# Linear attention on one core: two groups of score transposes stand ahead of the third projection in TensorE's order

### What is the reference?

```python
q = short_conv(x @ Wq, conv_wq)      # 4 taps along the tokens, then silu
k = short_conv(x @ Wk, conv_wk)
v = short_conv(x @ Wv, conv_wv)
beta = sigmoid(x @ Wb)
g = -exp(A_log) * softplus(x @ Wa + dt_bias)
q, k = l2norm(q) * dk ** -0.5, l2norm(k)

def _step(S, xs):                    # for every token
    qt, kt, vt, gt, bt = xs
    S = S * exp(gt)
    pred = einsum('bhk,bhkv->bhv', kt, S)
    delta = (vt - pred) * bt
    S = S + einsum('bhk,bhv->bhkv', kt, delta)
    return S, einsum('bhk,bhkv->bhv', qt, S)

o = o * rsqrt(mean(o * o, -1) + EPS) * norm_weight * silu(x @ Wg)
x = x + o @ Wo
```

### What does the change do?

In TensorE's list of a round the first two calls of `turn_low` move up. They stood behind job 3, with the first and second part of the quarter inverses ahead of them. They now stand directly behind `quarter_part`, ahead of job 2. Nothing else changes; the third call stays where it is, and so do the lists of the other engines.

```diff
                     run(s, pair_inverses, 1)
                     run(s, quarter_part)
+                    run(m, turn_low, 0)
+                    run(m, turn_low, 1)
                     run(c, job, 2)
                     run(s, quarter_inverses, 0)
                     run(c, job, 3)
-                    run(m, turn_low, 0)
                     run(s, quarter_inverses, 1)
-                    run(m, turn_low, 1)
                     run(d, turn_out, 1)
                     last(s, pairs.hidden_main, pe, 0)
                     run(s, half_part, 0)
```

### What does the profiler show before the change?

One profiled execution on the slowest core, in us unless ns is written; L12 is line 12 of the kernel. 1 busy time (PEld: TensorE's weight loads), 2 busy tenths in 40 slices (PEclk: granted clock), 3 DMA queues, 4 the chain that ended last, 5 costly groups with the idle time before them and its releaser, 6 DMA issues. The chain is left out here.

```text
span 1160.4 us, 26495 instructions
## 1 busy us (share of the span) xinstructions
PE 1098.4 (95%) x9990; PEld 937.1 (81%) x9990; DVE 829.4 (71%) x2423; ACT 628.2 (54%) x1607; POOL 209.6 (18%) x246
## 2 busy tenths in 40 slices
PE   6999999999999998999999999959889999998898
PEld 4898899889988998788888889846667777777687
DVE  5777467656765785867776775798998798877454
ACT  5644444444544453544434443457877877766552
POOL 0422222222222221441000000031022102220110
PEclk9999999999999999999999999978899999997899
DMA  9200000000000000201000000011000001100323
GB/s 310 89 6 2 1 1 1 1 1 1 1 1 1 1 1 22 80 1 29 1 1 1 1 1 1 32 60 32 3 34 33 25 10 34 33 2 2 103 69 105
DMA packets 26701, 32.90 MB, mean 28 GB/s; under 512 B 4960, under 2 KB 21968, under 8 KB 26576
## 3 DMA queue, kind: packets, MB, share of 16 engines
q1 hardware_dynamic: 26576, 31.22, 8.6%
HBM read 29.04 MB, written 2.17 MB: 27 GB/s over the span
## 5 line engine op out<-in xcount | busy, mean ns | idle before, releaser
L333 DVE TENSOR_TENSOR a_ps<-a_ps,causal 128x256 f32<-128x256 f32 x128 | 54.6, 427 | 92.8 <-PE a_ps L642 92.8
L1547 PE MATMUL b_ps<-ln_high,b_high 128*128 128x512 f32 x256 | 101.2, 395 | 1.1 <-ACT gate_up_raw L1462 1.1
L692 PE MATMUL a_ps<-a_wo_high,a_oT 128*128 128x256 f32 x512 | 101.2, 282 | 0.1
L1547 PE MATMUL b_ps<-ln_low,b_high 128*128 128x512 f32 x256 | 100.4, 392 | 0.0
L1547 PE MATMUL b_ps<-ln_high,b_low 128*128 128x512 f32 x256 | 100.1, 391 | 0.0
L316 POOL TENSOR_TENSOR a_probs<-a_probs,a_inv 128x256 f32<-128x256 f32 x64 | 40.1, 627 | 330.0 <-DVE a_inv L353 330.0
L1581 PE MATMUL b_ps<-b_wd_high,b_mid 128*128 128x256 f32 x512 | 96.4, 283 | 0.0
L508 ACT CAST a_oT<-a_ps 128x512 fp32r<-128x512 f32 x64 | 37.5, 586 | 107.2 <-PE a_ps L670 107.2
L494 ACT ACTIVATE a_probs<-a_ps,a_negmax 128x128 f32<-128x128 f32 x128 | 47.1, 368 | 89.2 <-DVE a_negmax L339 76.5
L1462 ACT ACTIVATE gate_up_raw<-b_ps 128x512 f32<-128x512 f32 x64 | 37.5, 598 | 95.7 <-PE b_ps L1547 95.6
L1347 DVE TENSOR_TENSOR gate_up_raw<-gate_up_raw,b_ps 128x512 f32<-128x512 f32 x64 | 42.9, 685 | 61.9 <-ACT gate_up_raw L1462 31.9
(11 more groups left out here) (434 smaller groups left out, 3010.0 us busy)
## 6 DMA issues: line engine op xcount, KB each, us to landing
gate_up_raw<-a_scratch SPq DMA_DIRECT2D x8, 768.0 KB, 3.7
gate_up_raw<-in_D_main SPq DMA_DIRECT2D x8, 304.5 KB
x<-in_hidden SPq DMA_DIRECT2D x4, 512.0 KB, 10.7
a_raw<-in_A_q SPq DMA_DIRECT2D x4, 512.0 KB, 7.6
gate_up_raw<-in_A_o SPq DMA_DIRECT2D x1, 2048.0 KB, 13.9
gate_up_raw<-in_B_g SPq DMA_DIRECT2D x1, 2048.0 KB, 12.3
gate_up_raw<-in_B_u SPq DMA_DIRECT2D x1, 2048.0 KB, 8.4
out<-x SPq DMA_DIRECT2D x8, 256.0 KB, 3.1
```

The costliest lines, as they stand in the source:

```text
L333: nc.vector.tensor_tensor(diagonals, diagonals, r.causal[:].rearrange("p (o k) -> p o k", o=1).to_broadcast([P, 2, P]), ALU.add).then_inc( ...
L692: mm = nc.tensor.matmul(ps[:, out_bank(job), 0:HID], opart, wpart, start=(k == 0 and j == 0), stop=(k == QUARTER - 1 and j == len(passes) ...
L1547: mm = nc.tensor.matmul(ps[:, bank, :], wpart, xpart, start=(j == 0), stop=(j == len(passes) - 1))
```

### How fast was the old version?

| what | value |
|---|---|
| median of 3 timed runs | 1165.02 us (1163.21 to 1169.12) |
| span of the profiled execution | 1160.4 us |
| time of the profiled execution by the clock of the runs | not given; its span stands for it |
| mean granted TensorE clock over the span | 0.965 |
| TensorE busy | 1098.4 us, 95% of the span |
| VectorE busy | 829.4 us, 71% |
| ScalarE busy | 628.2 us, 54% |
| GpSimd busy | 209.6 us, 18% |

### What was expected?

The prediction took TensorE, nearly always busy where the change acts, as the bound. It summed 4 us from the filled hole and 3 us from the clock to 7 us, from 1165 to 1158 us, range 1150 to 1166 us.

### Faster or slower?

The edit cost 0.68% of the run time.

Over seven runs each, the changed kernel takes 1174.08 us (1172.51 to 1179.99) against 1165.02 us (1163.09 to 1169.12) before. The ratio is 1.0068, with an interval of 1.0044 to 1.0093. The profiled execution took 1179.99 us, with a span of 1178.1 us.

A forecast was written before the change was run, and what follows sets the result against it.

The forecast's parts named there:

- The hole ahead of the third projection is filled: TensorE's wait ahead of the third projection, 4.3 us over four steady batches, would be filled by two groups of transposes.
- The same time falls out behind the projections, 4 us, and ScalarE passes it on: Behind the projections about 1.0 us in each of four batches, 4 us, would fall out; ScalarE would pass it on.
- A third of the clock's 10 us comes back, 3 us: With the hole filled, about a third of some 10 us lost to TensorE's low clock behind it returns, 3 us.
- The rival: Later projections three and four delay ScalarE, clock falls elsewhere: 1.2 us for six batches each, 1172 us; over 0.5% slower: 0.08.

### Why was the prediction wrong?

**The main cause.** The two groups of transposes already filled a hole. At their old place TensorE worked on them while ScalarE scaled the projections and copied the quarter inverses, which the half step (the step of the inversion from 64 to 128, line 3057) waits for. With them moved, TensorE's idle time is not less, it stands in another place: 1.25 to 1.3 us ahead of the half step in each of the steady rounds 3 to 6, and 1.8 us in round 1. Behind it the granted clock falls to the lower of its two levels (1.2 instead of 2.4 GHz), on the dense work that follows. In round 2 the loss is largest: 345 matmuls took 17 us at a clock of 0.50 where 349 had taken 11 us at 1.00, and from half step to half step rounds 1 to 2 took 48.8 us instead of 41.4. The mean clock went from 0.964 to 0.956, some 19 us more at the low level, which can cost 9.7 us at most (5 to 6 us by a straight line through the runs of the kernel before), and the time from 1165.0 to 1174.1 us. With the same transposes done in both places, the new and the old, the time was 1164.6 us, 0.9% under that of the changed kernel, and the clock 0.970, although every round had 1.2 us more to do. The transposes at the old places are all that this kernel does more than the changed one, and none of its steady rounds has a wait of over 0.4 us ahead of the half step. So it is shown that the loss comes from the emptied place and goes with the clock. How the 9.1 us split between the clock and the waits themselves is not shown. Why the clock stayed low for 17 us in round 2 is open: the stretch starts behind a wait of 1.33 us for VectorE (ahead of 854.95) that the kernel before has too (ahead of 847.10), at a clock of 1.00 on either side.

**"The hole ahead of the third projection is filled": right.** That wait fell from 4.3 us to 0.3 us over the steady rounds.

**"The same time falls out behind the projections, 4 us, and ScalarE passes it on": wrong, and the step that failed.** The idle time did not fall out, it came back as 5.1 us of waits ahead of the half step. ScalarE's waits for the projections were read as a sign that it would follow TensorE. They were 1.44, 0.48, 0.79 and 1.43 us long in the four steady rounds, and stood where projections ran at the low clock. Without them ScalarE has its own chain, from the masked scores to the copy for the half step, and it is 7.58 us long in every steady round. Before the change the half step started 8.63 to 10.11 us behind the scores. In the round with 8.63 us the two projections took 1.63 and 1.88 us instead of 1.13; at full clock TensorE would have been there after some 7.4 us (an estimate, 8.63 less 1.25), ahead of ScalarE. So what was to be had was the slow clock's, not the order's. Over the four rounds the half step did come 7.1 us sooner behind the scores (30.3 us in all instead of 37.4), but from there to the next scores the slow clock now cost more than that, 129.0 us instead of 118.9, and the rounds took 159.4 us instead of 156.3. (Counted from corner step to corner step, line 3067, four rounds take 155.3 us before and after; but that count ends behind the fourth slow stretch of the kernel before, 1012 to 1019 us, and ahead of the fourth one after the change, 1035 to 1042.)

**"A third of the clock's 10 us comes back, 3 us": wrong in sign.** The hole was closed in one place and opened in another, a little larger, so the clock fell as before in steady rounds; and in the early ones it fell for longer. From 855 to 872 us it was 0.50 where it had been 1.00. With the new order in rounds 0 to 2 alone the kernel took 0.55% longer, with that same stretch; from round 3 on alone, 0.23%.

**The place of the slow stretch counts.** Before, it lay on projections ahead of a point at which TensorE would have waited for ScalarE anyway, so part of it was hidden. After, it lies behind the half step, where TensorE is nearly always busy. A steady round with some 7 us at the low level took 39.4 to 39.6 us before and 39.6 to 40.1 us after, against 37 us where both holes were filled. This is read from single profiles; no run tests it by itself.

**The rival.** The way to 1172 us was named as later projections that delay ScalarE, with the clock falling elsewhere, at 1.2 us for each of six batches. The time was near, but by luck, as its price was put on the later projections. The first half was wrong: ScalarE does not wait for these projections in the changed kernel, in one steady round it is busy until 993.65 us while the last of them ends by 992.8. The second half, with a chance far too low, was what happened.

**Short holes and the clock.** In the profiles of the kernel before, the changed one and the one with both places filled, a slow stretch stands behind nearly every hole of 0.85 to 1.7 us in the steady rounds, and none in three rounds without such holes. The Trainium skill, "TensorE: Matmul & The Clock Gate", section "A second HAM failure mode: psum-queue depth-cycling", tells of a kernel in which short idle times of TensorE between groups of matmuls make the clock swing between its two levels. The traces here agree. They also show exceptions: with the new order from round 3 on alone, TensorE sat idle for 1.10 us ahead of 949.58, and the clock was 1.00 from 949 to 957 us; and in an early round of the kernel before it was 1.00 from 830 to 866 us with TensorE busy for only 29.0 of the 36 us and holes of up to 1.33 us.

### What carries over to other kernels?

Before an instruction is moved into a hole, ask what its old place was hiding: follow the next wait behind it to the engine that releases it, and add up that engine's own chain at full clock. If the chain is as long as the present distance, the move only carries the hole along. Where TensorE's clock falls behind nearly every hole, a hole ahead of dense TensorE work can be worse than the same hole ahead of a stretch that waits for another engine. Even work that nobody needs can pay for itself by filling one: here transposes done a second time brought the time 0.9% under that of the changed kernel, though not for certain under that of the kernel before (ratio 0.9978, interval 0.9952 to 1.0003).

### What did the runs show of the hardware?

- A hole of 1.2 to 1.3 us in otherwise dense TensorE work can be enough for the clock to fall: in the changed kernel it was 0.62 from 915 to 924 us, around the half step that had waited 1.29 us. The length of a hole alone does not settle it: one of 1.33 us ahead of 847.10 in the kernel before had 1.00 from 847 to 858 us behind it, and one of 1.10 us ahead of 949.58, with the new order from round 3 on alone, 1.00 from 949 to 957 us. In the kernel with the transposes in both places the clock stayed at 1.00 over three whole rounds in which TensorE was busy for 35.9 to 36.1 of 37 us.
- The low level can last while TensorE is busy: 17 us at 0.50 with a busy time of 17.00 us, in a stretch of small matmuls (32x32), scores and transposes. With the new order in rounds 0 to 2 alone, the same stretch stood behind one with 13.8 us busy of 17 that had run at 1.00. The kernel before passed the same instructions at 1.00. It is not the only long one: in round 7 the clock was 0.57 from 1047 to 1063 us in the kernel before (11.9 us busy of 16), and 0.50 from 1052 to 1068 us with the transposes in both places (15.3 us busy of 16).
- Cutting the hole ahead of the half step from 1.3 to 0.4 us by putting ScalarE's copies ahead of its scaling, at the price of one of 0.8 us at the next step (line 3067), did not help: the median clock was 0.9475, the lowest of all kernels here, and the time 0.82% over that of the kernel before.
